# Scores with queries stationary and in two row halves in a block of paged attention, self-attention and experts

## The diff under test

In the cached-key scores, each step multiplied a 128-row query tile, half of its rows zero, with the keys of two heads. Now two steps are issued together, each with 64 rows of queries and keys, one on the lower and one on the upper half of the rows, into four banks in place of two. `q_blk` is loaded whole, by one transfer in place of two. The buffer of probabilities has eight places in place of four, so that the columns of each place that are not written stay zero, and the third value tile of a sequence is read over 128 rows in place of 64.

In the self-attention the scores had keys stationary, so that they came out by key and were copied and transposed. Now the queries are stationary and the keys are laid out in blocks: scores come out by query, and the transposes and the four copies are gone. The projection of values and the product of probabilities and values are made in pieces of 64 stationary columns, and the normalisation is one instruction in place of four. Query and key columns change places (`query_columns` becomes `key_columns`, `qa_blk` and `ka_t` become `ka_blk` and `qa_t`). The value columns and their bias are reordered on the host to match.

```diff
-        q_blk = ar.take(PT, 2, 2, 2, P)
-        qa_blk = ar.take(KD, BT, 4, T)
-        pc = ar.take(4, 3 * P)
+        ka_blk = ar.take(KD, BT, 4, T)
+        pc = ar.take(8, 3 * P)
         va = ar.take(PT, 2, D)
+        q_blk = ar.take(PT, 4, P)
...
         LEAD = 4
+        SCORE_BANKS = (0, 1, 6, 7)
         PICKS = 7
...
-                    source = q_turned[bass.ds(i * PT + j, 1)].rearrange("a p (c n) -> p (a c) n", c=4)
-                    for g2 in range(2):
-                        rows = slice(64 * g2, 64 * g2 + 64)
-                        sp.dma_start(q_blk[rows, j, :, :, g2, :].rearrange("p b g n -> p (b g) n"), source[rows]).then_inc(q_loaded[j], 16)
+                    sp.dma_start(q_blk[:, j].rearrange("p b n -> p (b n)"),
+                                 q_turned[bass.ds(i * PT + j, 1)].rearrange("a p n -> p (a n)")).then_inc(q_loaded[j], 16)
...
-                pe.wait_ge(q_loaded[j], i * 32 + 32)
-                pe.wait_ge(keys_cop.sem, keys_cop.at(i, 3 * (j + 1)))
-                pe.wait_ge(masked.sem, masked.at(i, s + 1 - 2))
-                pe.matmul(bank[s % 2][:, 0:SPAN], q_blk[:, j, b, g // 2, g % 2, :],
-                          k_t[:, j, g // 2, b * SPAN:(b + 1) * SPAN], start=True, stop=True).then_inc(scored.sem, 1)
+                pe.wait_ge(q_loaded[j], i * 16 + 16)
+                pe.wait_ge(keys_cop.sem, keys_cop.at(i, 3 * (j + 1) if s < 2 else 3 * PT))
+                pe.wait_ge(masked.sem, masked.at(i, s + 2 - 4))
+                for g2 in range(2):
+                    rows = slice(64 * g2, 64 * g2 + 64)
+                    pe.matmul(bank[SCORE_BANKS[g + g2]][:, 0:SPAN], q_blk[rows, j, 2 * b + g // 2, :],
+                              k_t[rows, j, g // 2, b * SPAN:(b + 1) * SPAN], start=True, stop=True).then_inc(scored.sem, 1)
...
-                    mm = pe.transpose(bank[2 + s % 2][:, c * P:(c + 1) * P], pc[:, s % 4, c * P:(c + 1) * P], ident)
+                    mm = pe.transpose(bank[2 + s % 2][:, c * P:(c + 1) * P], pc[:, s % 8, c * P:(c + 1) * P], ident)
...
                 for c, tile in ((0, 0), (1, 1), (2, 4)) if b == 0 else ((1, 2), (2, 3), (0, 4)):
-                    r = slice(T * b, T * b + T) if tile == 4 else slice(0, P)
                     for g2 in range(2):
                         g = 2 * (m % 2) + g2
-                        mm = pe.matmul(bank[4 + m % 2][64 * g2:64 * g2 + 64, 0:P], kv[r, j, tile, CG * CHD + g * CHD:CG * CHD + (g + 1) * CHD],
-                                       pc_t[r, (2 * m + g2) % 4, c * P:(c + 1) * P], start=(tile in (0, 2)), stop=(tile == 4))
+                        mm = pe.matmul(bank[4 + m % 2][64 * g2:64 * g2 + 64, 0:P], kv[:, j, tile, CG * CHD + g * CHD:CG * CHD + (g + 1) * CHD],
+                                       pc_t[:, (2 * m + g2) % 4, c * P:(c + 1) * P], start=(tile in (0, 2)), stop=(tile == 4))
                 mm.then_inc(pv_done.sem, 1)
...
-                    if LEAD <= s < STEPS:
+                    if LEAD <= s < STEPS and s % 2 == 0:
...
+                key_columns(i, 1, (0, 1, 2, 3))
+                columns_of(i, w_a_q, o_t, 4, qa_done)
                 pe.wait_ge(masked.sem, masked.at(i, STEPS))
                 pe.wait_ge(p_cop.sem, p_cop.at(i, STEPS))
+                pe.wait_ge(ka_act.sem, ka_act.at(i, 1))
                 pe.wait_ge(qa_act.sem, qa_act.at(i, 1))
-                pe.wait_ge(qa_dve.sem, qa_dve.at(i, 1))
-                pe.wait_ge(ka_act.sem, ka_act.at(i, 1))

                 for half in range(2):
                     if half == 1:
                         pe.wait_ge(ka_dve.sem, ka_dve.at(i, 1))
+                        pe.wait_ge(qa_dve.sem, qa_dve.at(i, 1))
                     for j in range(PT):
                         for k in (2 * half, 2 * half + 1):
                             for b in range(2):
                                 n = 2 * j + b
-                                mm = pe.matmul(bank[2 + 2 * j + half][64 * b:64 * b + 64, k % 2 * 256:k % 2 * 256 + 256],
-                                               ka_t[:, k, n * T:(n + 1) * T], qa_blk[:, k, n].rearrange("p h t -> p (h t)"), start=True, stop=True)
-                        mm.then_inc(st_done.sem, 1)
-                for j in range(PT):
-
-                    pe.wait_ge(st_act.sem, st_act.at(i, j + 1))
-                    pe.wait_ge(st_dve.sem, st_dve.at(i, j + 1))
+                                mm = pe.matmul(bank[(2, 0)[j] + half][64 * b:64 * b + 64, k % 2 * 256:k % 2 * 256 + 256],
+                                               qa_t[:, k, n * T:(n + 1) * T], ka_blk[:, k, n].rearrange("p h t -> p (h t)"), start=True, stop=True)
+                        mm.then_inc(sa_done.sem, 1)
+
+                for j in range(PT):
+                    for b in range(2):
+                        n = 2 * j + b
+                        for k in range(KD):
+                            for r in range(2):
+                                mm = pe.matmul(bank[6 + j][64 * r:64 * r + 64, 256 * b:256 * b + 256], o_t[:, k, n * T:(n + 1) * T],
+                                               w_a_v[:, k, 256 * r:256 * r + 256], start=(k == 0), stop=(k == KD - 1))
+                    mm.then_inc(va_done.sem, 1)
+                for j in range(PT):
+                    pe.wait_ge(sa_exp.sem, sa_exp.at(i, j + 1))
+                    pe.wait_ge(qa_dve.sem, qa_dve.at(i, 1))
                     for h in range(HP):
-                        mm = pe.transpose(bank[(6, 0)[j] + h // 4][:, (h % 4) * P:(h % 4 + 1) * P],
-                                          st[:, j, h // 4, (h % 4) * P:(h % 4 + 1) * P], ident)
-                    mm.then_inc(sa_done.sem, 1)
-                for j in range(PT):
-                    for k in range(KD):
-                        mm = pe.matmul(bank[2 + j][:], o_t[:, k, j * P:(j + 1) * P], w_a_v[:, k, :], start=(k == 0), stop=(k == KD - 1))
-                    mm.then_inc(va_done.sem, 1)
-                for j in range(PT):
-                    pe.wait_ge(sa_exp.sem, sa_exp.at(i, j + 1))
-                    if j == 1:
-                        pe.wait_ge(sa_mask.sem, sa_mask.at(i, 4))
-                    for h in range(HP):
-                        mm = pe.transpose(bank[(4, 0)[j] + h // 4][:, (h % 4) * P:(h % 4 + 1) * P], pa[:, j, h], ident)
+                        mm = pe.transpose(bank[(4, 2)[j] + h // 4][:, (h % 4) * P:(h % 4 + 1) * P], pa[:, j, h], ident)
                     mm.then_inc(pa_tr.sem, 1)
                 for j in range(PT):
                     pe.wait_ge(pa_act.sem, pa_act.at(i, j + 1))
                     pe.wait_ge(pa_dve.sem, pa_dve.at(i, j + 1))
                     pe.wait_ge(va_cop.sem, va_cop.at(i, 2))
-                    pe.wait_ge(sa_mask.sem, sa_mask.at(i, 2))
                     for h in range(HP):
-                        mm = pe.matmul(bank[(6, 2)[j] + h // 4][:, (h % 4) * P:(h % 4 + 1) * P], pa_t[:, j, h, :],
-                                       va[:, j, :, h * T:(h + 1) * T], start=True, stop=True)
+                        for b in range(2):
+                            mm = pe.matmul(bank[(6, 2)[j]][64 * b:64 * b + 64, h * T:(h + 1) * T], pa_t[:, j, h, b * T:(b + 1) * T],
+                                           va[:, j, b, h * T:(h + 1) * T], start=True, stop=True)
                     mm.then_inc(pva.sem, 1)
...
                     for c in range(4):
-                        mm = pe.transpose(bank[4 + j][:, c * P:(c + 1) * P], oa[:, j, c // 2, c % 2], ident)
+                        mm = pe.transpose(bank[4 + j][:, c * P:(c + 1) * P], oa[:, j, c * P:(c + 1) * P], ident)
...
-                    if more:
-                        scores(i + 1, j)
+                if more:
+                    scores(i + 1, 0)
                 for j in range(PT):
                     if j == 1 and more:
                         scores(i + 1, 2)
...
-                if more:
-                    scores(i + 1, 3)
...
-                    act.wait_ge(st_done.sem, st_done.at(i, j + 1))
-                    nc.scalar.copy(st[:, j, 0], bank[2 + 2 * j][:]).then_inc(st_act.sem, 1)
...
-                    for c in range(2):
-                        ins = nc.scalar.copy(oa_t[:, j, 2 * c:2 * c + 2].rearrange("p h (b t) -> p b h t", b=2),
-                                             bank[4 + j][:, 2 * c * P:2 * (c + 1) * P].rearrange("p (b h t) -> p b h t", b=2, h=2))
-                    ins.then_inc(oa_cop.sem, 1)
+                    nc.scalar.copy(oa_t[:, j].rearrange("p k n -> p (k n)"), bank[4 + j][:]).then_inc(oa_cop.sem, 1)
...
-                dve.wait_ge(p_tr.sem, p_tr.at(i, s + 1 - 4))
+                dve.wait_ge(p_tr.sem, p_tr.at(i, s + 1 - 8))
                 dve.wait_ge(exped.sem, exped.at(i, s + 1 - 4))
                 dve.sem_inc(s_passed, 1)
-                nc.vector.tensor_tensor_reduce(out=pc[:, s % 4, b * T:b * T + SPAN], in0=bank[s % 2][:, 0:SPAN], in1=mk[:, b],
```

(118 more changed lines are left out.)

25 lines of the change are left out of this document (12 added, 13 removed).

## The computation

```python
def _L0_cond_ref(x, Wq, Wk, Wv, Wo, q_norm_scale, k_norm_scale, k_blocks, v_blocks, block_tables, kv_lens):
...
    scores = jnp.einsum('bghtd,bgsd->bghts', qg, k_all) * SCALE
    kpos = jnp.arange(S, dtype=jnp.int32)
    allowed = (kpos[None, None, :] <= pos[:, :, None]) & (kpos[None, None, :] > pos[:, :, None] - WINDOW)
    scores = jnp.where(allowed[:, None, None, :, :], scores, -jnp.inf)
    p = jax.nn.softmax(scores, axis=-1)
    o = jnp.einsum('bghts,bgsd->bghtd', p, v_all).reshape(Bx, H, Tx, HD)
    o = o.transpose(0, 2, 1, 3).reshape(Bx, Tx, H * HD)
    return jnp.einsum('bto,do->btd', o, Wo)

def _L0_attn_ref(x, Wq, bq, Wk, bk, Wv, bv, Wo, bo):
...
    scores = jnp.einsum('bhqd,bhkd->bhqk', q, k) / np.sqrt(hd)
    causal = jnp.tril(jnp.ones((S, S), dtype=bool))
    scores = jnp.where(causal[None, None], scores, -jnp.inf)
    probs = jax.nn.softmax(scores, axis=-1)
    attn = jnp.einsum('bhqk,bhkd->bhqd', probs, v)
    y = attn.transpose(0, 2, 1, 3).reshape(B, S, H)
    return y @ Wo.T + bo
...
x = x + _L0_attn_ref(_L0_cond_ref(x, ...), ...)
x = x + _L0_ffn_ref(_L0_cond2_ref(x, itok_B_0_15, L0_cond2_W, L0_cond2_b), ...)
return x
```

## Baseline

| | |
|---|---|
| time, median of 3 runs | 1068.14 us (1068.01 to 1072.11) |
| the profiled execution | 1070.83 us |
| its span in the trace | 1069.0 us |
| TensorE matmuls busy | 984.1 us, 92% |
| TensorE weight loads busy | 611.4 us, 57% |
| VectorE busy | 611.5 us, 57% |
| ScalarE busy | 374.7 us, 35% |
| GpSimd busy | 332.9 us, 31% |
| chain that ended last | TensorE 75%, VectorE 8%, issue 4%, ScalarE 3% |
| granted TensorE clock, mean | 0.974 of full |

### Its profile

The page is one execution under the profiler, slowest core; times in us unless marked ns, Lnnn a source line. Parts: engine busy times, 40 slices in busy tenths (PEclk is TensorE's granted clock), DMA queues, the critical chain, the costliest instruction groups (busy, mean ns, idle before and its releaser), DMA issues.

```text
span 1069.0 us, 16913 instructions
## 1 busy us (share of the span) xinstructions
PE 984.1 (92%) x4986; PEld 611.4 (57%) x4986; DVE 611.5 (57%) x1548; ACT 374.7 (35%) x1264; POOL 332.9 (31%) x342
## 2 busy tenths in 40 slices
PE   7689799899999999999999999999999499899996
PEld 3334344476476476476476586575575244656872
DVE  6698871257556646636636736745745375623960
ACT  2343341362452453442452543533432101732100
POOL 6300035047256255255255355363202200000000
PEclk9899899999999999999899999999899699999999
DMA  6544247131380370460650560650741644104420
GB/s 188 166 167 161 102 155 248 38 82 39 111 250 12 143 212 19 171 192 10 216 146 12 201 167 5 228 144 1 256 158 40 220 152 149 40 1 158 158 79 20
DMA packets 54901, 134.00 MB, mean 125 GB/s; under 512 B 16268, under 2 KB 24556, under 8 KB 47459
## 3 DMA queue, kind: packets, MB, share of 16 engines
q1 hardware_dynamic: 37248, 97.62, 26.9%
q0 software_dynamic: 12576, 23.64, 8.1%
q10 hardware_dynamic: 5042, 12.33, 3.6%
HBM read 128.75 MB, written 21.55 MB: 141 GB/s over the span
## 4 chain that ended last, share of the span: by engine, by line
PE 75%; DVE 8%; issue 4%; ACT 3%; POOL 1%; DMA 1%; DVEq 0%; ACTq 0%; POOLq 0%
PE bank L641 7%; PE bank L661 6%; PE bank L786 5%; PE bank L763 5%; PE bank L855 5%; PE bank L920 5%; PE bank L687 5%; PE bank L696 5%; PE bank L731 5%; PE bank L648 4%; PE bank L599 4%; PE bank L565 4%; PE bank L906 3%; PE bank L942 3%; PE bank L718 2%
## 5 line engine op out<-in xcount | busy, mean ns | idle before, releaser
L565 PE MATMUL bank<-arena 128*128 128x512 f32 x256 | 120.3, 625 | 28.3 <-DVE arena L1265 20.6
L565 PEld LDWEIGHTS bank<-arena 128*128 128x128 f32 x256 | 50.1, 201 | 88.9 <-issue 88.4
L641 PE MATMUL bank<-arena 128*128 128x320 f32 x256 | 99.5, 472 | 0.7 <-DVE arena L1349 0.7
L1043 ACT ACTIVATE arena<-arena 128x320 f32<-128x320 f32 x128 | 72.2, 564 | 76.5 <-DVE arena L1353 72.9
L1574 POOL DMA_INDIRECT arena<-kv_new,arena x80 | 79.8, 998 | 32.6 <-issue 23.2
L1349 DVE CUSTOM_DVE_ANT_0 arena<-bank,arena 128x320 f32<-128x320 f32 x128 | 62.8, 491 | 37.8 <-PE bank L641 20.0
L648 PE MATMUL bank<-arena 128*128 128x128 f32 x384 | 67.0, 285 | 15.0 <-DVE arena L1361 10.8
L1374 DVE TENSOR_SCALAR arena<-bank,arena 32x256 f32<-32x256 f32 x64 | 30.9, 482 | 78.8 <-PE bank L687 78.0
L1574 POOL DMA_INDIRECT arena<-in_cache,arena x64 | 65.9, 1030 | 31.2 <-issue 17.6
L648 PEld LDWEIGHTS bank<-arena 128*128 128x128 f32 x384 | 48.6, 145 | 47.2 <-issue 18.9
L1641 POOL TENSOR_TENSOR arena<-arena 128x512 f32<-128x512 f32 x16 | 24.8, 1551 | 156.9 <-DVE arena L1427 156.9
(11 more groups left out here) (194 smaller groups left out, 1818.9 us busy)
## 6 DMA issues: line engine op xcount, KB each, us to landing
arena<-in_w_exp SPq DMA_DIRECT2D x32, 1024.0 KB, 8.6
xh_rows<-arena SPq DMA_DIRECT2D x16, 512.0 KB, 2.7
arena<-in_f_qkv SPq DMA_DIRECT2D x8, 1024.0 KB, 4.8
arena<-in_w_main ACTq DMA_DIRECT2D x10, 512.0 KB
arena<-in_x_t ACTq DMA_DIRECT2D x16, 256.0 KB, 2.6
kv_new<-arena SPq DMA_DIRECT2D x16, 256.0 KB, 2.2
q_turned<-arena SPq DMA_DIRECT2D x16, 256.0 KB, 2.3
arena<-q_turned SPq DMA_DIRECT2D x32, 128.0 KB, 7.8
```

The costliest lines, as they stand in the source:

```text
L565: mm = pe.matmul(bank[2 * u + part][:], x_in[:, u, k, :], w_qkv[:, k, 512 * part:512 * part + 512], start=(k == 0), stop=(k == KD - 1))
L641: pe.matmul(bank[s % 2][:, 0:SPAN], q_blk[:, j, b, g // 2, g % 2, :], k_t[:, j, g // 2, b * SPAN:(b + 1) * SPAN], start=True, stop=True).t ...
L1043: nc.scalar.activation(cols, cols, ACT.Exp, bias=neg_c[:, s % 4:s % 4 + 1], scale=1.0 / 16.0, accum_out=sum_c[:, s % 4:s % 4 + 1]).then_in ...
```

## Expected

TensorE was taken to bound the kernel, with VectorE and ScalarE close behind. The terms 2.3 + 0.5 + 1.5 + 0.4 - 0.8 = 3.9 us a turn, 31 us in all, gave 1037 us, range 1020 to 1058.

## Measured

The edit saved 2.5% of the run time.

The changed kernel took 1043.09 us (median of four runs, 1040.75 to 1045.83) against 1068.98 for the kernel before beside it: a ratio of 0.9754, with a 95% interval of 0.9721 to 0.9787. That is 26 us less. The profiled executions differ by 30 us in span, 1069.0 to 1038.7: the one of the changed kernel was the fastest of its four (1040.75 us), and the one of the kernel before (1070.83 us) lies above its median.

A forecast was written before the change was run, and what follows sets the result against it.

The forecast's parts named there:

- The row halves run at once: Cached-key scores: two 64-row products run together, taking half of 61.3 us over five turns, up to 6.1 us a turn.
- that for the value tiles: Cached-value product: the third value tile at 128 rows instead of 64 gains up to 0.8 us a turn.
- The other way that was named: Row halves run serially, tile-shape changes cost drains, small value pieces cost 1.6 us a turn: about 1078 us; chance of slower 0.05.
- The score stage would give 2.3 us a turn: Cached-key score stage: ScalarE's load allows 3.6 us a turn; with waits between three equally loaded engines, 2.3 is taken.
- VectorE and ScalarE close behind TensorE: Whole loop turn: TensorE is the bound, busy 74.7 of 77.6 us, with the other two engines close behind.
- The expert stage would give 0.5 us a turn: Expert products: cached-key scores hidden among them give 0.5 us a turn more.
- Self-attention, scores without transposes: Self-attention scores: 1.94 us a turn of transposes goes, of which 1.5 is taken as gain.
- The reservation: Self-attention maximum: GpSimd, still issuing gathers, cannot fully use an earlier maximum, so 1.5 us a turn is taken.
- Self-attention, value product and normalisation: Self-attention: value product in 64-column pieces costs 0.5 us a turn; one normalisation instead of four gives 0.4 back.
- its 0.4: Self-attention normalisation: one instruction instead of four gives 0.4 us a turn.
- Value projection in halves: Self-attention: projecting the values in halves costs 0.3 us a turn more.

## Review

### Why the prediction was right, and which terms of its sum were not

**The time and the direction held, the time partly by luck.** Forecast were 1037 us (1020 to 1058) and faster; measured 1043.1, from 1069.0. The main cause of the gain is the shorter self-attention: with only its part of the change the kernel took 1047.4 us, while the cached-key part alone took 1070.5 us against 1070.1 for the kernel before, no difference, and added to the self-attention part it gave 4.3 us. The forecast had put only 1.1 of its 3.9 us a turn into the self-attention; it was 2.8.

**The row halves run at once: right.** The prediction took this from the column halves of the expert product. One 128x320 score product with half its rows zero had occupied TensorE for 0.77 us (61.3 us over 80), two 64-row ones occupy it for 0.84 us together (33.6 us over 40). From start to start the pair took 0.74 us and one full product had taken 0.54 to 0.64. This agrees with the Trainium skill, TensorEngine Tiling (Array Packing), Key Properties, by which different tiles load weights and multiply in parallel. TensorE's busy time for the scores fell by 5.5 us a turn (up to 6.1 forecast), and that for the value tiles by 1.7 (up to 0.8 forecast). The other way that was named, halves one after the other, a cost at every change of tile shape and 1078 us, did not come: the kernel with the scores between the transposes has one change of shape more in every two steps and was the fastest measured, 1031.0 us.

**The score stage would give 2.3 us a turn, held back by ScalarE's load: wrong size and wrong reason.** At full clock it gave 1.05 us from the first value tiles on. ScalarE was not full: eight steps went from 11.55 to 10.98 us with ScalarE busy for 9.21 and TensorE for 9.76, and moving each pair of scores between two steps' transposes brought two steps from 2.75 to 2.50 us and the kernel to 1031.0 us, with the same work. What stopped it was the order on TensorE. The old scores had been cover: some 0.6 us of TensorE work in which ScalarE copied the probabilities. The change issued them in pairs, ahead of both transposes, and the value tiles then waited 0.32 us for the copy. The load of an engine bounds a stage from below; it does not say that the stage reaches the bound. Nor were VectorE and ScalarE close behind TensorE over a whole turn: of 77.6 us they were busy for 45.5 and 32.7.

**The expert stage would give 0.5 us a turn: it came, and was given back.** That stage ended 0.63 us sooner (10.61 to 9.98) and the start of the score stage took 0.64 us more (4.55 to 5.19). The chain there runs from the last expert product through VectorE's bias, router score and division of probabilities; taking TensorE's own work from beside it gained nothing.

**What the forecast left out: the clock.** The changed order made TensorE wait for 1.69 and 1.20 us at the start of the score stage where it had waited 1.30 and 0.60. In the cached-key part alone the granted clock then fell in every turn but the first (0.79, then 0.57 of full, over some 10 us), between its levels of 2.4 and 1.2 GHz, and a turn took 78.5 us where, with the waits filled with transposes that nobody reads, it took 76.5 at clock 1.00; the kernel went from 1070.5 to 1059.9 us by adding work. That is how the cached-key part alone gained nothing. In the whole change the clock fell in four turns, 7.4 us together; with the waits filled the kernel took 1039.4 us, although the added work cost 3.8 us in the first turn. By the Trainium skill, TensorE: Matmul & The Clock Gate, The HAM clock gate, the throttled state is the default and activity releases it. These runs agree so far as added transposes kept the clock at 1.00.

**Self-attention, scores without transposes: 1.5 of 1.94 us a turn forecast, measured 1.85.** The reservation was that GpSimd, still issuing gathers, would start the subtraction of the maximum too late. It did, in all seven turns that have gathers. In the sixth, VectorE ended the second maximum at about 624.1 us, and GpSimd subtracted from 626.30 on, right behind its last gather:

```profile
621.05 1.22 DVE L1379 TENSOR_REDUCE arena<-arena 128x16 f32<-128x1024 f32 x1
622.90 1.22 DVE L1379 TENSOR_REDUCE arena<-arena 128x16 f32<-128x1024 f32 x1
625.27 1.00 POOL L1559 DMA_INDIRECT arena<-kv_new,arena  x1 [0.30 <-issue]
626.30 3.77 POOL L1618 TENSOR_TENSOR arena<-arena 128x1024 f32<-128x1024 f32 x2
```

It began 4.0 us behind the first maximum there and 2.3 in the six other turns. But TensorE had the projection of values to do meanwhile: in the six it waited 0.41 us ahead of the second half of the transposes of the probabilities, and in the sixth turn 1.31 and 0.76 us, and the stretch ahead of them took 18.9 us for 17.54. The waits of the changed kernel over five turns, total, times, longest:

```profile
PE bank L732 <- ACT arena L1074: 3.7, 6, 1.3
```

**Self-attention, value product and normalisation: +0.5 and -0.4 us a turn forecast, -0.82 together measured.** The sign of the first was wrong: 64 records of 64 columns took 2.08 us where 32 of 128 columns had taken 3.83, 0.033 us a record and not 0.085. But that saving was not used. VectorE in the changed kernel beside the product that ran from 632.23 to 634.3 us:

```profile
632.34 0.69 DVE L1391 COPY arena<-bank 128x512 f32<-128x512 f32 x1 [1.16 <-PE bank L732]
633.07 1.22 DVE L1394 TENSOR_REDUCE arena<-arena 128x16 f32<-128x1024 f32 x1
634.32 0.26 DVE L1396 RECIPROCAL arena<-arena 128x16 f32<-128x16 f32 x1
634.61 0.70 DVE L1399 TENSOR_TENSOR arena<-bank,arena 128x512 f32<-128x512 f32 x1
```

and in the kernel before, beside the product that ran from 573.53 to 577.36 us, with TensorE's wait for it over five turns:

```profile
573.97 1.22 DVE L1403 TENSOR_REDUCE arena<-arena 128x16 f32<-128x1024 f32 x1
575.22 0.25 DVE L1405 RECIPROCAL arena<-arena 128x16 f32<-128x16 f32 x1
575.70 1.73 DVE L1411 TENSOR_TENSOR arena<-bank,arena 64x256 f32<-64x256 f32 x4 [0.22 <-PE bank L746]
...
L757 PE MATMUL bank<-arena 128*128 128x128 f32 x40 | 6.1, 276 | 1.2 <-DVE arena L1411 1.2
```

In the changed kernel copy, sum, reciprocal and normalisation follow each other, and TensorE waits 1.14 us for the last of them. The gain is the normalisation's, 0.70 us as one instruction for 1.73 as four: cut into four again, with the faster value product kept, the stretch was 4.26 us, no shorter than the 4.04 before, and with one it is 3.22. That kernel took 1068.6 us; 8 of its 25 us more are this stretch, and most of the rest was spent at a lower granted clock. The forecast gave no row for its 0.4. While the value product took 3.83 us of the 4.04, a shorter normalisation could give only the 0.21 us that TensorE waited for it, by these rows; the old value product with one normalisation was not run. So the two edits needed each other.

**Value projection in halves, +0.3 forecast: it cost nothing,** 35.4 us over five turns for 35.2.

**Why 1037 came near.** The forecast had 1.7 us a turn too little in the self-attention and about 1.8 us a turn too much in the score and expert stages, and the clock took 7.4 us in the changed kernel against about 6.1 before. The total was close because two misses went opposite ways, and that was luck.

### What to carry to other kernels

Before counting a removed stretch of an in-order engine as gain, ask which wait it had covered: look at what the next instruction needs, how long that takes on the other engine, and what is left between. Price a chain after the edit and not by the wait that the old trace shows ahead of it: behind a wait of 0.21 us stood 1.73 us of serial work, which became the limit once its neighbour shrank. When TensorE's work is cut and the stage is not, look at the granted clock of the stretch behind each new wait, in every turn, and try moving independent work into the gap.

### What the runs showed of the hardware

- In the changed kernel TensorE waited for 1.6 to 1.7 and then 0.9 to 1.3 us at the start of the score stage in every turn but the first. In the fifth turn the granted clock was 0.50 of full in the 4.5 us that followed; in three others it fell too, and in three it stayed at 1.00.
- The length of the two waits does not by itself say in which turn the clock falls. With 1.30 and 0.60 us it fell in two turns of eight in the kernel before, and in three with the self-attention part alone. With 1.7 and 0.8 to 1.15 us it fell in all seven turns behind the first with the cached-key part alone, and there the clock was lower already in the transposes between the two waits. With 1.7 and at most 0.5 us, the scores between the transposes, it fell in all seven as well, and the score stage had 0.94 in every turn; so there is more to be had, which was not tried. With both waits filled it stayed at 1.00 in all seven turns, in both kernels tried. Why the same waits cost the clock in one turn and not in the next stays open.
- Behind a single wait of 2.18 us (the normalisation in four instructions) the output product took 5.27 us for 3.7 in six turns of eight.
- Adding 22 transposes a turn that nobody reads made a kernel 10.5 us faster (1070.5 to 1059.9).
- A float32 product of 64 stationary and 64 moving columns took 0.033 us a record with its partner on the other column half (64 records in 2.08 us), far below the 0.085 us a record of the value tiles with 128 moving columns before.
